# Rebuilding the sequential scan of an attention kernel: scores kept as coefficient rows on 50 partitions

**Profiler page.** How to read it: one execution, slowest core, us unless ns; L and a number is a source line. 1 busy time by engine, 2 the same in 40 slices (tenths; PEclk the granted TensorE clock), 3 DMA queues, 4 the chain that set the end, 5 groups by cost and what they waited for, 6 DMA issues and landing times.

```text
span 712.8 us, 18188 instructions; the slowest of 8 cores (710.6 to 712.9 us)
## 1 busy us (share of the span) xinstructions
PE 596.5 (84%) x3997; PEld 477.9 (67%) x3997; DVE 645.4 (91%) x5456; ACT 516.2 (72%) x2194; POOL 311.5 (44%) x590
## 2 busy tenths in 40 slices
PE   4466657899986789997679999779999999999996
PEld 2344445666654566665456666658999999999986
DVE  2799999999999999999999999789888888888866
ACT  2788888788887888888778888446576676675742
POOL 1454453667664266666426666425304214215001
PEclk9999999999999999999999999979999999999998
DMA  4122217000000000000000000000000000000000
GB/s 108 32 75 75 61 30 252 1 3 2 1 2 1 3 1 2 2 2 2 2 0 2 2 2 2 1 1 1 2 1 1 2 1 1 1 2 2 1 2 16
DMA packets 5819, 12.53 MB, mean 18 GB/s; under 512 B 976, under 2 KB 2640, under 8 KB 5584
## 3 DMA queue, kind: packets, MB, share of 16 engines
q1 hardware_dynamic: 5712, 11.37, 5.8%
HBM read 11.10 MB, written 0.26 MB: 16 GB/s over the span
## 4 chain that ended last, share of the span: by engine, by line
DVE 55%; PE 37%; POOL 3%; issue 2%; ACT 2%; DMA 1%; POOLq 0%; DVEq 0%; ACTq 0%
DVE terms L1009 10%; PE bank L1279 9%; DVE terms L976 9%; DVE bank L986 8%; PE bank L1585 8%; DVE k_scores L1001 7%; PE bank L1612 6%; DVE terms L989 6%; DVE terms L996 5%; DVE coeffs L1014 4%; PE bank L1625 2%; PE bank L1626 2%; PE bank L1392 2%; PE bank L1539 2%; PE bank L1443 2%
## 5 line engine op out<-in xcount | busy, mean ns | idle before, releaser
L1372 PE MATMUL bank<-base_scores,raw 32*32 32x31 f32 (+15 forms) x896 | 131.2, 230 | 85.0 <-DVE raw L996 69.4
L1372 PEld LDWEIGHTS bank<-base_scores,raw 32*32 32x32 f32 x896 | 79.2, 135 | 157.8 <-DVE raw L996 141.3
L714 ACT ACTIVATE bank<-k_scores,shift 32x32 f32<-32x32 f32 x448 | 140.0, 313 | 53.2 <-DVE k_scores L1001 38.9
L723 ACT ACTIVATE k_scores<-bank,coeffs 32x31 f32<-32x31 f32 (+1 forms) x448 | 121.4, 271 | 16.2 <-PE bank L1372 5.9
L1009 DVE CUSTOM_DVE_ANT_0 terms<-k_scores,bank 32x32 f32<-32x32 f32 x446 | 113.5, 254 | 1.6 <-ACT k_scores L723 0.4
L1001 DVE SCALAR_TENSOR_TENSOR k_scores<-bank,score,shift 32x1 f32<-32x1 f32 x447 | 91.0, 204 | 0.0
L976 DVE CUSTOM_DVE_ANT_0 terms<-k_scores,bank 32x32 f32<-32x32 f32 x447 | 88.7, 198 | 0.0
L989 DVE CUSTOM_DVE_ANT_0 terms<-k_scores,bank 32x32 f32<-32x32 f32 x447 | 80.2, 179 | 0.0
L450 POOL TENSOR_TENSOR vm<-vm 128x256 f32<-128x256 f32 (+1 forms) x32 | 19.1, 597 | 132.3 <-DVE vm L1112 131.0
L996 DVE CUSTOM_DVE_ANT_0 terms<-coeffs,bank 32x32 f32<-32x32 f32 x448 | 76.3, 170 | 0.0
L865 ACT COPY pT<-bank 128x512 f32<-128x512 f32 x64 | 37.4, 585 | 53.6 <-PE bank L1279 53.3
(11 more groups left out here) (254 smaller groups left out, 1729.1 us busy)
## 6 DMA issues: line engine op xcount, KB each, us to landing
wraw<-in_wsplit SPq DMA_DIRECT2D x21, 256.0 KB, 2.8
wo<-in_wo SPq DMA_DIRECT2D x1, 4096.0 KB, 17.3
rows<-in_rows SPq DMA_DIRECT2D x1, 320.0 KB, 4.9
xs<-in_x SPq DMA_DIRECT2D x1, 256.0 KB, 3.6
w<-in_w SPq DMA_DIRECT2D x1, 256.0 KB, 5.8
out<-probs SPq DMA_DIRECT2D x2, 128.0 KB, 1.8
attn_rows<-in_attn_rows SPq DMA_DIRECT2D x1, 128.0 KB, 4.6
wsel<-in_wsel SPq DMA_DIRECT2D x1, 128.0 KB, 4.7
```

The lines of the kernel that those rows point to most:

```text
L714: nc.scalar.activation(by_slot(e_row[n % 2]), row(m, u), ACT.Exp, bias=shift[:, n % 2:n % 2 + 1], scale=-1.0, accum_out=z_row[n % 2]).then ...
L723: nc.scalar.activation(key_block(m)[:, u, after(u):], column_bank[:, 0:ROWS - after(u)], ACT.Identity, scale=coeffs[:, m % 2, 1, c:c + 1]) ...
L1372: nc.tensor.matmul(column_bank[:, 0:ROWS - after(u)], raw[:, n % 4, 0:1].to_broadcast([KEYS, KEYS]), base_scores[:, m % 2, after(u):ROWS], ...
```

**Old kernel.**

| what | value |
|---|---|
| time, median of 3 runs | 715.24 us |
| span of the profiled execution | 712.8 us |
| VectorE busy over the span | 645.4 us (91%) |
| TensorE, ScalarE, GpSimd busy over the span | 596.5, 516.2, 311.5 us |
| VectorE busy from 250 to 350 us (in the scan) | 99.56 of 100 us |
| TensorE, ScalarE busy in the same stretch | 86.94, 83.18 us |
| an expert value matmul (128x256), mean in that stretch | 582 ns for the first of three, 415 ns for the others |
| stretch from 510 to 712 us (attention and feed-forward) | TensorE busy 194.63 of 202 us |

**Computes.**

```python
B, T, D, W = 8, 512, 128, 64
q_local = feature @ wq_w + wq_b
def step(buf, q_i):                                   # buf: the last 64 values
    ki = concatenate([buf, zeros((B, 1, D))], axis=1)
    scores = einsum('bwd,d->bw', q_i[:, None, :] * ki, w2_w) + w2_b[0]
    alpha = softmax(scores, axis=1)
    v_i = einsum('bwd,bw->bd', ki, alpha)
    return concatenate([buf[:, 1:], v_i[:, None]], axis=1), v_i
_, vs = scan(step, feature[:, :W], qs)                # 448 steps
y = layer_norm(tanh(v_local) * feature + feature)
```

**Patch.** Partitions 0 to 31 of a new tile `keys` [50, 2, 34] hold the coefficients of the keys, and partitions 32 to 49 the scores of the tile's 16 queries and the next tile's first two. One VectorE operation on 50 partitions then makes a new key's coefficients and its scores for all queries. TensorE fetches the row of query n+2 onto all 50 partitions: a matmul with a one-hot column of the identity, and a second with the negated one that subtracts the row's minimum, kept as column `LEAST`. ScalarE reads the row from PSUM, and VectorE writes the newest score into it there. The score two ahead, the minimum of each row and ScalarE's `column` are gone. The three matmuls of an expert value half are issued at listed steps. The preparation once a tile is rewritten for 50 partitions; of it only the sizes and places are shown.

```diff
-NEXT = 3
 OLD = W - TILE
 KEYS = 2 * TILE
-ROWS = KEYS + 2
-KEYS_OF_TILE = TILE * ROWS
-REACHED = ROWS + TILE
+QUERIES = TILE + 2
+PARTS_USED = KEYS + QUERIES
+BEYOND, LEAST = KEYS, KEYS + 1
...
-HALF_VALUES = ((0, 3, 2, 1), (2, 6, 5, 6), (5, 5, 7, 6), (7, 3, 9, 3), (11, 2, 13, 6), (13, 3, 15, 2))
-OLD_MEANS_AT = 8
-VT_BANK_HALF, SCORES_BANK_HALF, MEANS_BANK_HALF = 1, 4, 2
+HALF_VALUES = (((0, 0, 2), 5, (0, 4), 6), ((2, 5, 5), 6, (0, 7), 4), ((7, 7, 9), 3, (0, 10), 3),
+               ((9, 10, 10), 6, (0, 12), 2), ((11, 11, 13), 2, (0, 14), 6), ((13, 14, 14), 3, (1, 0), 3))
+OLD_MEANS_AT = (8, 8, 9)
+NEXT_LEAST_AT, OWN_AT = 9, 13
...
-        base_scores = early("base_scores", [KEYS, 2, REACHED])
-        means_T = early("means_T", [P, 2, KEYS])
-        not_given = early("not_given", [KEYS, 2 * KEYS])
-        own_rows = early("own_rows", [KEYS, 2])
-        base_bias = early("base_bias", [KEYS, 2])
-        coeffs = early("coeffs", [KEYS, 2, 2, KEYS])
+        base_scores = early("base_scores", [KEYS, PARTS_USED])
+        keys = early("keys", [PARTS_USED, 2, KEYS + 2])
+        e_all = early("e_all", [PARTS_USED, 2, KEYS])
+        z_all = early("z_all", [PARTS_USED, 2])
...
-        raw = early("raw", [KEYS, 4, 2])
-        score = early("score", [KEYS, 2])
-        terms = early("terms", [KEYS, 4, KEYS])
+        raw = early("raw", [PARTS_USED, 2])
+        score = early("score", [PARTS_USED, 2])
+        terms = early("terms", [PARTS_USED, 2, KEYS])
...
+        z_row = [z_all[:, i:i + 1] for i in range(2)]
+        rz_row = [bank[4][0:PARTS_USED, i:i + 1] for i in range(2)]
...
+        def half_of_row(m):
+            return slice(TILE + m % 2 * TILE, 2 * TILE + m % 2 * TILE)
+        def row(n):
+            return bank[n % 2][0:PARTS_USED, TILE:TILE + KEYS]
+        def beside(m):
+            begin = m % 2 * 3 * TILE
+            return slice(begin, begin + TILE)
+        def row_with_own(n):
+            m = FIRST + n // TILE
+            begin = m % 2 * TILE
+            return bank[n % 2][0:PARTS_USED, begin:begin + 2 * KEYS].rearrange("p (g x) -> p g x", g=2)[:, :, 0:TILE]
+        def window(m):
+            return qT[:, m * TILE - KEYS:m * TILE + QUERIES]
...
             def row_softmax(n):
-                m, u = FIRST + n // TILE, n % TILE
-                act.wait_ge(s["max_ready"], n + 1)
-                nc.scalar.activation(by_slot(e_row[n % 2]), row(m, u), ACT.Exp, bias=shift[:, n % 2:n % 2 + 1],
-                                     scale=-1.0, accum_out=z_row[n % 2]).then_inc(s["e_ready"], 1)
-            def column(n):
-                m, u = FIRST + n // TILE, n % TILE
-                act.wait_ge(s["col_mm"], n + 1)
-                act.wait_ge(s["c_kept"], n + 1)
-                c = column_of(n)
-                nc.scalar.activation(key_block(m)[:, u, after(u):], column_bank[:, 0:ROWS - after(u)], ACT.Identity,
-                                     scale=coeffs[:, m % 2, 1, c:c + 1]).then_inc(s["col_ready"], 1)
+                b = n % 2
+                if n:
+                    act.wait_ge(s["key_ready"], n)
+                else:
+                    act.wait_ge(s["row_ready"], 1)
+                if n and n % TILE == 0:
+                    scores = row_with_own(n)
+                else:
+                    scores = row(n).rearrange("p (g w) -> p g w", g=2)
+                nc.scalar.activation(e_all[:, b, :].rearrange("p (g w) -> p g w", g=2), scores, ACT.Exp, scale=-1.0,
+                                     accum_out=z_row[b]).then_inc(s["e_ready"], 1)
...
                     n = (m - FIRST) * TILE + u
                     row_softmax(n)
-                    if n == 1:
-                        base(m)
-                    if n:
-                        column(n - 1)
-                    if u == 0 and n:
...
-            def shift_of(n, newest):
-                m, u = FIRST + n // TILE, n % TILE
-                return nc.vector.tensor_tensor_reduce(
-                    by_slot(terms[:, 3, :]), row(m, u), by_slot(all_but(newest, n)), 1.0, FAR, ALU.add, ALU.min,
-                    shift[:, n % 2:n % 2 + 1])
+                nc.vector.tensor_reduce(old_min[:], bank[2][0:PARTS_USED, 0:OLD + 1], AX, ALU.min).then_inc(s["old_max"], 1)
...
             def step(n):
                 m, u = FIRST + n // TILE, n % TILE
                 b = n % 2
                 dve.wait_ge(s["e_ready"], n + 1)
-                rz, raw_n = rz_row[b], raw[:, n % 4, 0:1]
+                rz, e = rz_row[b], e_all[:, b, :]
+                own_keys = keys[:, m % 2, :]
                 scored = own.count(nc.vector.reciprocal(rz, z_row[b]))
-                e = by_slot(e_row[b])
                 if n + 1 < STEPS:
+                    dve.wait_ge(s["row_ready"], n + 2)
                     scored = own.count(nc.vector.tensor_tensor_reduce(
-                        by_slot(terms[:, 0, :]), row(m, u + 1), e, 1.0, 0.0, ALU.mult, ALU.add, score[:, b:b + 1]))
+                        terms[:, 0, :], row(n + 1), e, 1.0, 0.0, ALU.mult, ALU.add, score[:, b:b + 1]))
+                def weights():
+                    return own.count(nc.vector.tensor_tensor_reduce(
+                        terms[:, 1, :], own_keys[:, 0:KEYS], e, 1.0, 0.0, ALU.mult, ALU.add, raw[:, b:b + 1]))
+                def newest():
+                    own.written(scored)
+                    if n + 1 < STEPS:
+                        at = TILE + column_of(n)
+                        nc.vector.scalar_tensor_tensor(bank[(n + 1) % 2][0:PARTS_USED, at:at + 1], rz, score[:, b:b + 1],
+                                                       floor[:], ALU.mult, ALU.max).then_inc(s["key_ready"], 1)
                 if u == 0:
                     dve.wait_ge(s["c_reset"], m - FIRST + 1)
-                if n:
+                    newest()
+                    if m > FIRST:
+                        keys_of_last_tile(m, zeros[queries_of_tile, 0:1])
+                        least_with_old(m)
+                    weighed = weights()
+                else:
                     dve.wait_ge(s["c_kept"], n)
-                nc.vector.tensor_tensor_reduce(terms[:, 1, :], coeffs[:, m % 2, 0, :], e_row[b], 1.0, 0.0,
-                                               ALU.mult, ALU.add, raw_n).then_inc(s["c_ready"], 1)
-                if n + 1 < STEPS:
-                    own.written(scored)
-                    nc.vector.scalar_tensor_tensor(key_block(m)[:, u, u + 1:u + 2], rz, score[:, b:b + 1],
-                                                   shift[:, 1 - b:2 - b], ALU.mult, ALU.max).then_inc(s["max_ready"], 1)
-                else:
-                    own.written(scored)
-                if n + 2 < STEPS:
-                    if n:
-                        dve.wait_ge(s["col_ready"], n)
-                    second = own.count(nc.vector.tensor_tensor_reduce(
-                        by_slot(terms[:, 2, :]), row(m, u + 2), e, rz, 0.0, ALU.mult, ALU.add,
-                        key_block(m)[:, u, u + 2:u + 3]))
+                    weighed = weights()
+                    newest()
+                if u == NEXT_LEAST_AT and m + 1 < TILES:
+                    least_of_next_rows(m)
+                    dve.wait_ge(s["least_met"], m - FIRST + 1)
+                own.written(weighed)
                 c = column_of(n)
-                dve.wait_ge(s["c_ready"], n + 1)
-                nc.vector.tensor_tensor(coeffs[:, m % 2, :, c], raw[:, n % 4, :], rz.to_broadcast([KEYS, 2]), ALU.mult)\
+                nc.vector.scalar_tensor_tensor(own_keys[:, c:LEAST + 1:LEAST - c], rz.to_broadcast([PARTS_USED, 2]),
+                                               raw[:, b:b + 1], own_keys[:, BEYOND:LEAST + 1], ALU.mult, ALU.min)\
                     .then_inc(s["c_kept"], 1)
-                if n + 2 < STEPS:
-                    own.written(second)
-                    if u == TILE - 2:
-                        dve.wait_ge(s["band_ready"], 2 * (m + 1 - FIRST) + 2)
-                    own.count(shift_of(n + 2, column_of(n + 1)))
...
+            def selected(p, negative=False):
+                return (neg_ident if negative else ident)[0:PARTS_USED, p:p + 1].to_broadcast([PARTS_USED, PARTS_USED])
+            def less_least(n, m, p, columns):
+                nc.tensor.matmul(bank[n % 2][0:PARTS_USED, columns], selected(p, True),
+                                 keys[:, m % 2, LEAST:LEAST + 1].to_broadcast([PARTS_USED, columns.stop - columns.start]),
+                                 start=False, stop=True, skip_group_check=True).then_inc(s["row_ready"], 1)
+            def scores_of_row(n, m, p, columns, keys_, first=True):
+                nc.tensor.matmul(bank[n % 2][0:PARTS_USED, columns], selected(p), keys[:, m % 2, keys_],
+                                 start=first, stop=False, skip_group_check=True)
+            def plain_row(n):
+                m, u = FIRST + n // TILE, n % TILE
+                scores_of_row(n, m, KEYS + u, slice(TILE, TILE + KEYS), slice(0, KEYS))
```

(158 more changed lines are left out.)

225 lines of the change are left out of this document (100 added, 125 removed).

**Forecast.** The prediction took a new loop through TensorE, 1.07 us a step against 0.97, to bound the scan: 715 + 45 (448 steps) + 8 (expert matmuls) - 2 (shorter start) is about 766 us, range 716 to 806 us.

**After the run.** The edit cost 30.3% of the run time.

The changed kernel takes 931.19 us (median of 4 runs, 930.51 to 931.52) against 715.01 us for the kernel before in the same runs: a ratio of 1.303, 95% interval 1.3008 to 1.3045. It is 216 us slower.

A forecast was written before the change was run, and what follows sets the result against it.

The forecast's parts named there:

- a second loop, through TensorE: Scan: step n+1 reads a row TensorE can fetch only after step n's column store; 1.07 us a step, 0.10 above 0.97.
- the one through ScalarE: Scan: write to exponential 0.24 us, write to reciprocal 0.63, reciprocal to next write 0.31; no step below about 0.94 us.
- Column store to the row's reader: Scan: store 0.18 us, hand-over 0.06, weight load to reader 0.35, second matmul 0.13.
- The store and the hand-over: Scan: column store as a scalar-tensor-tensor 0.18 us, then a hand-over of about 0.06 us, an estimate.
- The saved time: Scan: loop of 1.07 us set against 0.97 with once-a-tile work; 0.10 more a step, 45 us over 448 steps.
- TensorE's other matmuls: Scan: some steps' two expert matmuls, about 0.4 us each, can hold the next row up; about 8 us in all.
- The strongest way to the other side: Scan: row pair in time for reciprocal's end, ScalarE's 0.94 us loop sets pace, about 703 us; chance of faster 0.18.

**Why the prediction was wrong.**

**The direction and the reason for it were right.** The prediction said that the change closes a second loop, through TensorE (VectorE stores a key's coefficient column, TensorE fetches a row from it, VectorE takes the newest score and the basis weights, `raw`, with it, and stores the next column), and that this loop is longer than the one through ScalarE: 1.07 us a step against 0.97 with the work once a tile. The plain step, one with none of the work done once a tile, measured 1.207 us against 0.945 before, and that is the main cause of the loss: 448 x 0.262 = 117 of 216 us. Without the second matmul of each row the plain step fell to 1.033 us and the kernel to 864.4 us, 67 less than the changed kernel's 931.2; with the column stored before the newest score is written, which wrote that score 0.25 us later and made ScalarE's side longer, the plain step did not grow (1.196 us). TensorE's side sets the pace. What failed is the sum. It fell 165 us short: 61 are the plain step, priced at 1.07 us; 61 are a cost through GpSimd that was put at nothing; 39 are certain steps of each tile, which hold 47 us where 8 were given.

**The loop was taken too short, by 0.13 us.** Column store to the row's reader was put at 0.18 + 0.06 + 0.35 + 0.13 = 0.72 us; it is 0.84. The store and the hand-over are 0.26 us, as good as forecast. The rest was priced by a 32x32 matmul with 30 columns that ScalarE read, 0.35 us from weight load to reader, plus 0.13 for the second; the pair takes 0.58 us (load at 401.91, reader at 402.49). With one matmul left it was 0.42 us from its weight load to its reader instead of 0.35, and the second costs 0.174 us of a step instead of 0.13. The changed matmuls are 50x50: weight loads of 179 and 203 ns on average where they were 135, matmuls of 274 where they were 230. The prediction took a row of one shape, with one reader, for another; whether the shape or VectorE as the reader makes the 0.07 us of the first matmul was not tried.

**The saved time was counted from the wrong step.** The prediction subtracted 0.97 us, a step of before with all the work done once a tile in it, from a bare loop of 1.07, as if that work were hidden after the change. It isn't: with plain steps of 1.207 us, certain steps of each tile hold another 39 us more than before. At the first step of a tile the column store comes 0.9 us after the newest write, behind the scores of the last tile's keys and their minimum; in steps 10 and 11 TensorE comes to the row after matmuls for the older keys and two expert matmuls, 3.25 us for two steps in 14 tiles. With the exponentials also written to PSUM, where no product is held, the 28 first steps hold 26 us above plain ones and steps 9 to 11 hold 19. No run took this work away: this part is read from the traces, not shown by a run. Moving a ScalarE copy that stood in the way by one step moved the loss to the next step and left the time at 930.8 us. The prediction gave TensorE's other matmuls 8 us.

**A cost was missing altogether: GpSimd.** The prediction had no term for it. Moving the exponentials from PSUM to SBUF made the weights product (the sum of products of `keys` and the exponentials, which gives `raw`) the one VectorE operation of a step with both inputs in SBUF. It takes 0.18 us, but up to 2.6 us while GpSimd works, 61 us in all over the scan. With the exponentials written a second time, into PSUM, and read there by this product, none took over 0.181 us, and the kernel took 873.5 us, 58 less. With GpSimd's gate multiplication and first sums left out instead, the held time halved and the kernel took 898.5 us. The Trainium skill states this on "SBUF — State Buffer", in "Who interferes with whom": a VectorE instruction with two SBUF inputs gets the second one through an interface that it shares with GpSimd's reads, as an exclusive lock for a whole instruction. The trace agrees: a product that began at 398.59 us ended at 400.24, when a GpSimd multiplication of 1.90 us, begun at 398.30, ended at 400.20, and the score product with one input in PSUM never took over 185 ns. The diff showed `e_all` and `keys` as SBUF tiles and the profile of the kernel before showed GpSimd 44% busy; the step was to be had before the run.

**The sum as it should have been:** 117 us plain steps + 61 held products + 39 in steps of the preparation = 217, measured 216. With the exponentials in PSUM for the product and one matmul per row, both together, the kernel took 798.2 us: 448 x 0.088 = 39 us of plain step and about 44 of the particular steps stay over the 715 of before.

The strongest way to the other side (the row arrives before the reciprocal's end, ScalarE's loop sets the pace) didn't come about: the row's reader starts 0.41 us after the reciprocal, where 0.08 to 0.09 would be enough. That loop by itself would be about 0.88 us now and not 0.94, as newest write to reciprocal fell from 0.63 to 0.56 us. The 703 us given for this way are a small slip: 715 less 448 x 0.03 is 702.

**What to carry to other kernels.**

In a sequential loop over several engines, write down every cycle of dependences after the change, not only the load of the busiest engine, and price a matmul in it from a row of the same shape, from the start of what it waits for to the start of what reads it: VectorE lost two operations of seven per step here and the step got 28% longer, because its last operation now feeds TensorE, which feeds an early one of the next step. When a tile moves from PSUM to SBUF, look at each VectorE operation that reads it: if its other tensor input is in SBUF too and GpSimd is working, it can be held for the length of whole GpSimd instructions, and leaving one of the two inputs in PSUM keeps it clear.

**What the runs showed that was not expected.**

- Where a held operation's time depends on when it meets another engine's instructions, any change of the step's length shifts the sum: VectorE's weights products were held for 61 us in the changed kernel, 70 with one matmul per row, 42 with store and newest write swapped, with the same work on GpSimd. A gain of a few per cent in such a kernel can come from that alone.
- What a GpSimd instruction costs depends on when the weights product meets it. 21 products that ended with the multiplication by broadcast gates (1.90 us) have 27 of the 61 us, while 21 that ended with the 128x512 sums behind it have 3 us: each of these began with only 0.27 us of the sum left. In the changed kernel all 105 products that began with over 0.25 us left of a GpSimd instruction were held, 102 of them until its end, within 0.05 us.
- GpSimd instructions on one element a partition don't hold the product. With column store and newest write swapped, 30 products began while GpSimd had 0.35 to 0.42 us left of such an instruction of about 0.55 us (both inputs in SBUF), and none took over 0.18 us. By a lock for the whole instruction they would have been held; here the measurement decides.
- ScalarE's exponential takes 190 ns on 50 partitions, reading PSUM and writing SBUF, where it took 313 ns on 32 partitions, reading strided scores in SBUF with a bias and writing PSUM; the second one of the run with exponentials in PSUM, from PSUM to PSUM and without the sum of its row, took 177 ns. Which of the differences does it was not tried. From newest write to reciprocal this shortened ScalarE's side from 0.63 to 0.56 us, but that side no longer sets the pace.
- An instruction that waits for its own engine's accumulator leaves a gap that another instruction can fill for nothing: the newest write between weights product and column store cost the store 0.02 us.
